# The last chunk of a gated feed-forward layer: gate and up products apart instead of side by side, and four weight remainders on GpSimd

**Trace summary.** One profiled execution on the slowest core, in us unless ns is written; L12 is line 12 of the kernel. 1 busy time (PEld: TensorE's weight loads), 2 busy tenths in 40 slices (PEclk: granted clock), 3 DMA queues, 4 the chain that ended last, 5 costly groups with the idle time before them and its releaser, 6 DMA issues. The chain is left out here.

```text
span 878.7 us, 18013 instructions
## 1 busy us (share of the span) xinstructions
PE 793.3 (90%) x6632; PEld 518.4 (59%) x6632; DVE 687.9 (78%) x1027; ACT 524.5 (60%) x959; POOL 352.7 (40%) x292
## 2 busy tenths in 40 slices
PE   3999999999999999998999998998569978999995
PEld 2863433333333333332388887887458867999884
DVE  5789899999999999995157666568996895555477
ACT  4420688878788888887854335352657634666452
POOL 5430245545753564368210000014784771444300
PEclk9985599999999999999999999999695999999998
DMA  6597022222222222100049000000105223444342
GB/s 236 194 214 269 2 45 53 52 53 53 47 55 54 58 55 59 34 16 16 14 147 183 1 1 13 1 1 21 41 5 229 81 92 78 125 123 124 116 152 72
DMA packets 59510, 69.97 MB, mean 80 GB/s; under 512 B 24768, under 2 KB 46400, under 8 KB 59040
## 3 DMA queue, kind: packets, MB, share of 16 engines
q1 hardware_dynamic: 55272, 58.30, 25.2%
q0 software_dynamic: 3408, 9.38, 3.0%
q10 hardware_dynamic: 744, 1.15, 0.4%
HBM read 40.07 MB, written 26.62 MB: 76 GB/s over the span
## 5 line engine op out<-in xcount | busy, mean ns | idle before, releaser
L680 ACT ACTIVATE probs_t<-psum 128x512 f32<-128x512 f32 x512 | 271.8, 601 | 99.2 <-PE psum L780 97.5
L694 DVE TENSOR_REDUCE row_max<-psum 128x1 f32<-128x1024 f32 x256 | 298.9, 1215 | 9.1 <-PE psum L764 7.5
L621 POOL TENSOR_TENSOR lut_sum<-lut_sum,lut_tmp 128x1080 f32<-128x1080 f32 x60 | 151.9, 2532 | 163.5 <-DVE lut_tmp L719 162.8
L764 PE MATMUL psum<-KS,QS 48*128 48x512 f32 x512 | 191.6, 476 | 18.1 <-DVE row_max L694 15.6
L780 PE MATMUL psum<-QS,KS 50*128 50x512 f32 x512 | 195.3, 472 | 1.2 <-ACT probs_t L680 1.2
L780 PEld LDWEIGHTS psum<-QS,KS 50*128 50x128 f32 x512 | 83.4, 190 | 135.6 <-ACT probs_t L680 127.5
L792 PE MATMUL psum<-probs_t,VS 128*32 128x512 f32 x1024 | 139.6, 618 | 1.0
L764 PEld LDWEIGHTS psum<-KS,QS 48*128 48x128 f32 x512 | 82.7, 201 | 75.2 <-DVE row_max L694 69.9
L2307 POOL DMA_INDIRECT y_rows<-y_slot,ids x39 | 37.4, 960 | 60.9 <-ACT y_slot L2366 60.6
L719 DVE TENSOR_SCALAR lut_tmp<-lut_idx,lut 128x1080 f32<-128x1080 int32 x60 | 48.8, 814 | 10.2 <-POOL lut_sum L621 10.2
L1177 POOL TENSOR_TENSOR rstd<-var_eps,minus_half 128x4 f32<-128x4 f32 x8 | 8.3, 1043 | 101.9 <-DVE var_eps L1172 101.9
(11 more groups left out here) (306 smaller groups left out, 1795.3 us busy)
## 6 DMA issues: line engine op xcount, KB each, us to landing
KS<-k_rows SPq DMA_DIRECT2D x31, 192.0 KB, 4.4
QS<-q_rows SPq DMA_DIRECT2D x31, 192.0 KB, 4.8
x_rows<-zero_rows SPq DMA_DIRECT2D x1, 4992.0 KB, 18.6
x_slot<-x_rows SPq DMA_DIRECT2D x39, 128.0 KB
m_raw<-experts_w SPq DMA_DIRECT2D x2, 2432.0 KB, 12.1
q_rows<-part SPq DMA_DIRECT2D x8, 512.0 KB, 8.7
y_token<-y_rows SPq DMA_DIRECT2D x8, 512.0 KB, 7.9
x_tok<-x SPq DMA_DIRECT2D x4, 512.0 KB, 7.7
```

The costliest lines, as they stand in the source:

```text
L621: nc.gpsimd.tensor_tensor(wsum[:, c % 2, :], wsum[:, c % 2, :], wtmp[:, slot % 2, :], ALU.add).then_inc(lut_add, 1)
L680: nc.scalar.activation(pt[:, k % NPT, :], ring(k)[:], ACT.Exp, scale=float(E) ** -0.5).then_inc(p_ready, 1)
L694: nc.vector.tensor_reduce(mx[:, n % 2, col:col + 1], m.psum[:, 2 * (k % 2):2 * (k % 2) + 2, :], AX_XY, ALU.max).then_inc(max_done, 1)
L764: mm = nc.tensor.matmul(MX[k % 2][h][:], QS[n % NQK][rows(g, NROW), st * P:(st + 1) * P], KS[n % NQK][rows(g, NROW), h * BLK:(h + 1) * BLK ...
```

**Old kernel.**

| what | value |
|---|---|
| median of three runs | 880.48 us (878.92 to 885.33) |
| the profiled execution: its own time, its span | 880.48 us, 878.7 us |
| PE busy | 793.3 us (90%) |
| DVE busy | 687.9 us (78%) |
| ACT busy | 524.5 us (60%) |
| POOL busy | 352.7 us (40%) |

**Task.**

```python
w = lut[idx]                      # idx: (688, 256) gate and up, (256, 688) down
gate = einsum('bsh,oh->bso', x, lut[gate_idx])
up   = einsum('bsh,oh->bso', x, lut[up_idx])
h    = silu(gate) * up            # 688 wide
g    = silu(einsum('bsh,oh->bso', h, lut[down_idx]))
x    = x + attention(x) * g
```

**Modification.** The last chunk is done as the others: gate and up with 6 matmuls each in banks of their own, 48 columns wide, and its down products with 3 matmuls each over 48 partitions. ScalarE's additional copy of the last chunk and its semaphore go. The four remainders of the next stage's weights (`wl[1..3]` and `wol1`) move from VectorE, where each is one subtraction of 128 x 512, to GpSimd, where three of them are one subtraction of 128 x 1536 and the fourth one of 128 x 512, both in the second block. The looked-up row is shorter by 32 elements of 4320, so a piece of the table work has 1072 elements instead of 1080.

```diff
-GUW = 2 * FULL + HALF_P + REST
-    m.NLUT = KC * GUW + NI * E
+    m.NLUT = KC * 2 * INTER + NI * E
...
     def ffn_gpsimd(pool):
...
             for i in range(2):
                 inverse_deviation(pool, m, g, i)
+            if g == 0:
+                pool.wait_ge(wh_ready, 4)
+                nc.gpsimd.tensor_tensor(wl[:, 1:4, :, :], raw[:, 2:5, :, :], wh[:, 1:4, :, :], ALU.subtract).then_inc(wl_ready, 1)
+                nc.gpsimd.tensor_tensor(m.wol1[:], raw[:, 5, :, :], m.woh1[:], ALU.subtract).then_inc(wl_ready, 1)
...
     def ffn_scalar(act):
...
-                if c == NI - 1:
-                    nc.scalar.activation(hh[0:n, k % 3, :], hf[up, k % 2, :], ACT.Copy).then_inc(rest_done, 1)
...
     def ffn_vector(dve):
...
-                if (tb, c) in LOW_AT:
-                    j = LOW_AT.index((tb, c))
-                    dve.wait_ge(wh_ready, j + 1)
-                    nc.vector.tensor_tensor(wl[:, 1 + j, :, :] if j < 3 else m.wol1[:], raw[:, 2 + j, :, :],
-                                            wh[:, 1 + j, :, :] if j < 3 else m.woh1[:], ALU.subtract).then_inc(wl_ready, 1)
...
         def up(tb, c):
...
-            if c == NI - 1:
-                i, n = 2 * FULL, HALF_P + REST
-                mm = three(nc, bank[s][0:n, :], [(fh[:, kc, i:i + n], fl[:, kc, i:i + n],
-                                                  m.xTh[:, kc, cols], m.xTl[:, kc, cols]) for kc in range(KC)])
-                mm.then_inc(gu_ps, 1)
-                return
             for w in range(2):
-                i = w * FULL + i0
+                i = w * INTER + i0
                 mm = three(nc, bank[s + w][0:n, :], [(fh[:, kc, i:i + n], fl[:, kc, i:i + n],
                                                       m.xTh[:, kc, cols], m.xTl[:, kc, cols]) for kc in range(KC)])
...
         def down(tb, c):
...
-            if c == NI - 1:
-                pe.wait_ge(rest_done, tb + 1)
...
-                if c < NI - 1:
-                    mm = three(nc, bank[4 + i][:, 0:E], [(hh[:, k % 3, tok], hl[:, k % 3, tok], dh[:, c, :], dl[:, c, :])],
-                               start=(c == 0), stop=False)
-                else:
-                    nc.tensor.matmul(bank[4 + i][:, 0:E], hh[:, k % 3, tok], dl[:, c, :], start=False, stop=False)
-                    mm = nc.tensor.matmul(bank[4 + i][:, 0:E], hh[:, k % 3, tok], dh[:, c, :], start=False, stop=True)
+                mm = three(nc, bank[4 + i][:, 0:E], [(hh[0:n, k % 3, tok], hl[0:n, k % 3, tok],
+                                                      dh[0:n, c, :], dl[0:n, c, :])],
+                           start=(c == 0), stop=(c == NI - 1))
```

More of the change, by code:

```diff
@@ L49 @@
 NI = (INTER + P - 1) // P
-FULL = (NI - 1) * P
-REST = INTER - FULL
-HALF_P = P // 2
-GUW = 2 * FULL + HALF_P + REST
 EPS = 1e-5
@@ L598, in attend_sync @@
         sp.dma_start(lut[:], a["lut"].rearrange("(o s) -> o s", o=1).broadcast_to([P, LUT])).then_inc(lut_in, 16)
-        sp.dma_start(idx[:, 0:KC * GUW].rearrange("p (c n) -> p c n", c=KC),
+        sp.dma_start(idx[:, 0:KC * 2 * INTER].rearrange("p (c n) -> p c n", c=KC),
                      a["gu_idx"].rearrange("(c p) n -> p c n", p=P)).then_inc(idx_in, 16)
-        sp.dma_start(idx[:, KC * GUW:].rearrange("p (c n) -> p c n", c=NI),
+        sp.dma_start(idx[:, KC * 2 * INTER:].rearrange("p (c n) -> p c n", c=NI),
                      a["down_idx"].rearrange("(c p) n -> p c n", p=P)).then_inc(idx_in, 16)
@@ L793, in weigh @@
                                  start=(t == 0), stop=(t == NTT - 1)).then_inc(pv_done, 1)
-        fh = m.fh[:, 0:KC * GUW].rearrange("p (c n) -> p c n", c=KC)
-        fl = m.fl[:, 0:KC * GUW].rearrange("p (c n) -> p c n", c=KC)
+        fh = m.fh[:, 0:KC * 2 * INTER].rearrange("p (c n) -> p c n", c=KC)
+        fl = m.fl[:, 0:KC * 2 * INTER].rearrange("p (c n) -> p c n", c=KC)
         first = slice(0, BLK)
@@ L807, in up_two @@
                 pe.wait_ge(max_done, NG * NST)
-            cols = slice(w * FULL + c * P, w * FULL + (c + 1) * P)
+            cols = slice(w * INTER + c * P, w * INTER + (c + 1) * P)
             for i in (2 * r, 2 * r + 1):
@@ L899, in ffn_stage @@
     NQ = NI + 1
[L900 to L903, removed]
+    fh = m.fh[:, 0:KC * 2 * INTER].rearrange("p (c n) -> p c n", c=KC)
+    fl = m.fl[:, 0:KC * 2 * INTER].rearrange("p (c n) -> p c n", c=KC)
+    dh = m.fh[:, KC * 2 * INTER:].rearrange("p (c n) -> p c n", c=NI)
+    dl = m.fl[:, KC * 2 * INTER:].rearrange("p (c n) -> p c n", c=NI)
     pieces = parts(INTER, P)
-    rest = slice(HALF_P, HALF_P + REST)
-    rest_done = sem("rest_done")
     def gate_out(act, tb):
@@ L953, in ffn_sync @@
         sp.wait_ge(wh_ready, 5)
-        sp.wait_ge(wl_ready, 5)
+        sp.wait_ge(wl_ready, 3)
         sp.wait_ge(wc_ps, 1)
@@ L980, in ffn_scalar @@
                     act.wait_ge(h_done, k - 1)
-                up = rest if c == NI - 1 else slice(0, n)
-                nc.scalar.activation(sg[up, k % 2, :], bank[(tb * NQ + c) % 2 * 2][0:n, :],
+                nc.scalar.activation(sg[0:n, k % 2, :], bank[(tb * NQ + c) % 2 * 2][0:n, :],
                                      ACT.Silu).then_inc(silu_done, 1)
@@ L988, in ffn_scalar @@
                     act.wait_ge(down_done, k - 2)
-                nc.scalar.activation(hh[up, k % 3, :], hf[up, k % 2, :], ACT.Copy).then_inc(hi_done, 1)
-                if c == NI - 1:
-                    nc.scalar.activation(hh[0:n, k % 3, :], hf[up, k % 2, :], ACT.Copy).then_inc(rest_done, 1)
+                nc.scalar.activation(hh[0:n, k % 3, :], hf[0:n, k % 2, :], ACT.Copy).then_inc(hi_done, 1)
                 if tb == 0 and c >= NI - NB:
@@ L1005, in ffn_scalar @@
                 gate_out(act, tb)
-    LOW_AT = [(1, NI - 1), (2, NI - 2), (2, NI - 1), (NB - 1, NI - 2)]
     def ffn_vector(dve):
@@ L1029, in ffn_vector @@
                     dve.wait_ge(hi_done, k - 1)
-                if tb >= 1 and c == 1:
-                    dve.wait_ge(rest_done, tb)
-                s = (tb * NQ + c) % 2 * 2
-                if c < NI - 1:
-                    up, gated, low = slice(0, n), bank[s + 1], hl
-                else:
-                    up, gated, low = rest, bank[s], hh
-                nc.vector.tensor_tensor(hf[up, k % 2, :], gated[up, :], sg[up, k % 2, :], ALU.mult).then_inc(h_done, 1)
+                nc.vector.tensor_tensor(hf[0:n, k % 2, :], bank[(tb * NQ + c) % 2 * 2 + 1][0:n, :],
+                                        sg[0:n, k % 2, :], ALU.mult).then_inc(h_done, 1)
                 dve.wait_ge(hi_done, k + 1)
@@ L1040, in ffn_vector @@
                     dve.wait_ge(down_done, k - 2)
-                nc.vector.tensor_tensor(low[up, k % 3, :], hf[up, k % 2, :], hh[up, k % 3, :],
+                nc.vector.tensor_tensor(hl[0:n, k % 3, :], hf[0:n, k % 2, :], hh[0:n, k % 3, :],
                                         ALU.subtract).then_inc(lo_done, 1)
@@ L1105, in down @@
         def down(tb, c):
+            i0, n = pieces[c]
             k = tb * NI + c
             pe.wait_ge(lo_done, k + 1)
-            if c == NI - 1:
-                pe.wait_ge(rest_done, tb + 1)
             if c == 0 and tb >= 1:
@@ L1690, in turn_b @@
                     pe.wait_ge(m.c_in, 80)
-                    pe.wait_ge(m.wl_ready, 5)
+                    pe.wait_ge(m.wl_ready, 3)
                     pe.wait_ge(m.xb_ready, TPB)
@@ L2690, in gap @@
         return np.zeros((n, v.shape[1]), v.dtype)
-    def no_entry(v, n):
-        return np.full((n, v.shape[1]), LUT, v.dtype)
-    down_idx, gate_idx, up_idx = i["L0_ffn_down_idx"].T, i["L0_ffn_gate_idx"], i["L0_ffn_up_idx"]
-    rest = rows(down_idx[FULL:], no_entry(down_idx, HALF_P - REST))
+    down_idx = i["L0_ffn_down_idx"].T
     def by_part(w, n):
@@ L2723 @@
         cos=cos, sin=sin, cosk=cos_k, sink=sin_k, wo=i["L0_attn_W_O"].T, lut=i["L0_ffn_lut"],
-        gu_idx=rows(gate_idx[:FULL], up_idx[:FULL], gate_idx[FULL:], no_entry(gate_idx, HALF_P - REST), up_idx[FULL:]).T,
-        down_idx=rows(down_idx[:FULL], rest, rest),
+        gu_idx=rows(i["L0_ffn_gate_idx"], i["L0_ffn_up_idx"]).T,
+        down_idx=rows(down_idx, gap(down_idx, NI * P - INTER)),
         wx_t=i["L1_attn_Wx"].T, ww=i["L1_attn_Ww"], wk=i["L1_attn_Wk"], wr=i["L1_attn_Wr"], wv=i["L1_attn_Wv"],
```

**Effect.** Slower: a run takes 0.77% more time than it did.

| | before | changed |
|---|---|---|
| median of 20 runs each | 882.04 us (878.92 to 887.53) | 888.05 us (886.5 to 894.12) |
| profiled execution: own time, span | 880.48, 878.7 us | 885.5, 883.7 us |

The ratio is 1.0077, 95% interval 1.0056 to 1.0097: slower by 6.8 us of 882.04, between 4.9 and 8.5. (The two medians themselves lie 6.0 us apart.)

The account below looks back on a forecast made before the run. TensorE was taken to bound the feed-forward stage: 5.5 us for wide matmuls plus 1.9 us for down products, less 0.7 us of hidden wait, gave +6.7 us, 887 us, range 883.5 to 890.

Parts of the forecast that it names:

- TensorE bounds the stage, and each added matmul costs its distance to the next: Feed-forward stage: TensorE busy 126.4 of 130 us, so added matmuls lengthen it one by one, 7.4 us.
- the 512-column ones at 0.23 us: Gate and up of the last chunk: 6 more matmuls in each of 4 blocks, 24 x 0.23 = 5.5 us.
- the 256-column ones at 0.12 us: Last chunk's down products: 4 more matmuls a block, 16 x 0.12 = 1.9 us.
- a wait that more cover would hide: TensorE's wait for chunk five's low part after six short matmuls disappears: about 0.2 us a block, 0.7 us in all.
- The distances stay the same with 48 contracted rows: Last chunk's down products: 16 added 256-column matmuls priced at the usual 0.12 us between neighbours, 1.9 us.
- GpSimd's subtractions cost TensorE nothing, since VectorE has slack: Four subtractions on nearly idle GpSimd, long before their results are needed; sharing with VectorE should cost TensorE nothing.
- the 4.8 us forecast: Estimated time of the four moved subtractions on GpSimd, 2,048 / 1,080 x 2.5 = 4.8 us.
- its way to the far side: GpSimd's long subtractions slow VectorE until TensorE waits, 891 us; slower by over 1% (889.3 us) had chance 0.16.
- The smaller table pieces count for nothing: Table pieces shrink by 0.7%, but GpSimd mostly waits for VectorE there, so no gain was counted.
- the 1.1 us that the forecast set aside: GpSimd's possible saving from the shorter table pieces, 1.1 of 151.9 us, not counted in the sum.

**Why the prediction held in its number, and where two steps failed.**

The changed kernel is slower by 6.8 us (ratio 1.0077, 1.0056 to 1.0097), 888.05 us; forecast were 887 us and a range of 883.5 to 890. The main cause is what the forecast said: TensorE sets the pace in the feed-forward stage, and it got 40 more matmuls. But two of its steps failed, both to the dear side, and the stage itself grew by 10.1 us and not by 6.7. From the traces, one execution a kernel except before (the stage from the first Silu to the last gate):

| what the kernel has | stage, us | step |
|---|---|---|
| before (two executions) | 101.7, 101.9 | |
| 24 matmuls of 512 and 16 of 256 columns more, 128 contracted rows | 108.3 | +6.6 |
| the same, the last down products over 48 rows | 109.7 | +1.4 |
| the same, four subtractions on GpSimd instead of VectorE: the change | 111.8 | +2.1 |

**TensorE bounds the stage, and each added matmul costs its distance to the next: right.** The forecast was 5.5 us for the 512-column ones at 0.23 us, 1.9 us for the 256-column ones at 0.12 us, less 0.7 us for a wait that more cover would hide: 6.7 us. With 128 rows in every matmul the stage grew by 6.6. The 24 wide matmuls less the hidden wait were 4.8 us (109.7 with all apart, 104.9 with gate and up side by side and three down matmuls), which is 5.5 - 0.7; the two were not measured one by one. Only 48 instead of 112 columns of weights made no matmul shorter: the distance is 0.23 us with either.

**The distances stay the same with 48 contracted rows: wrong, 1.4 us.** The forecast took the down distance from matmuls over 128 rows. Where TensorE goes from 128 rows to 48 and back, four distances a block are longer by about 0.1 us each; with the down products over 128 rows they are usual and the stage takes 108.3 us instead of 109.7. The Trainium skill ("TensorEngine Tiling (Array Packing)", Key Properties) says that a change of the tiling mode drains TensorE. The longer distances on either side of the 48-row matmuls agree with that; that it is a drain no run here shows.

**GpSimd's subtractions cost TensorE nothing, since VectorE has slack: wrong, 2.1 us.** The forecast looked at sums over 130 us, in which VectorE was busy for 65% and GpSimd for 8%. What counted was the place: ScalarE's fourth rounding releases the subtractions (3.50 and 1.34 us, the 4.8 us forecast) just as VectorE begins four normalizing operations, 1.38 us of work, and VectorE has to give the next chunk's product right behind them. They lasted 5.56 us, TensorE waited 1.88. Back on VectorE, where the same subtractions are four times 0.69 us, that group had 1.38 us again and the stage was 2.1 us shorter. The move alone, with gate and up still side by side, made the stage 3.3 us longer. Started after the group, the same subtractions on GpSimd cost nothing (109.8 us), because nothing that TensorE needed at once stood behind them. The forecast named this collision as its way to the far side, for 891 us; it happened.

The Trainium skill ("SBUF — State Buffer", SBUF: two separate sides) says that VectorE and GpSimd share one pair of SBUF ports as an exclusive lock, held for a whole instruction, against which stand VectorE operations in a two-port mode or with two SBUF inputs (the latter if GpSimd's operation reads SBUF, as it does here). The traces agree: the first normalizing operation, which began 0.05 us behind GpSimd's of 3.50 us, lasted 3.61 us instead of 0.41; a difference of two SBUF tensors beside the subtraction took 2.00 instead of 0.69; a product with one input in PSUM kept its 0.69. That the normalizing operation runs in a two-port mode no row shows.

**The smaller table pieces count for nothing: not settled.** From the first to the last exponential, the stretch in which the tables are made, the two executions of before took 348.9 and 348.8 us and the changed kernel 347.8. Two other kernels with the old piece size took 349.8 and 352.2, three with the new one 348.0, 349.8 and 356.3. TensorE's clock fell at different places in this stretch from kernel to kernel, so a gain of about 1 us, the 1.1 us that the forecast set aside, can neither be shown nor ruled out.

**The total agrees with the sum, but not for the reasons of the forecast.** The stage gave 10.1 us, the whole time by its ratio 6.8 (4.9 to 8.5), the two profiled spans 5.0. The low figure of the spans comes from the execution of before that happened to be traced: against its second trace (span 874.4 us) the changed kernel's span is 9.3 us longer and its stage 9.9. What differs between executions is above all TensorE's clock, which falls in different places. One fall, of about 2 us, stood right behind the stage in the first execution of before, and in neither the second nor the changed kernel's.

The mean granted clock of whole executions says more. In 59 of the kernel before it was 0.9333 on average, in 33 of the changed kernel 0.9368. Among those with a mean of up to 0.933, of 0.934 to 0.937 and of 0.938 or more, the changed kernel is slower by 10.0, 8.9 and 9.7 us on average. So beside a like clock it costs about what its stage grew by, and the rest, some 3 us, is a clock that was low for less of the time. That was hardly the draw of 20 executions: three other kernels with gate and up apart had 0.9370 on average in 32 executions, two with gate and up side by side 0.9318 in 19, and on each of the two chips that ran them the kernels with gate and up apart stood above the kernel before. (10 us more at full clock would by themselves raise the mean by only 0.0008, an estimate.) Why the clock is low for less time there stays open. The forecast had no such term, so the agreement of 887 with 888.05 is luck in that part: two missed costs of 3.5 us were offset by some 3 us outside the changed stage.

**What to carry to other kernels.**

Where TensorE sets the pace, price an added matmul by its distance to the next in the trace, and look separately at every place where the number of contracted rows changes, since a half-empty matmul costs as much as a full one and here some 0.2 us more on each side of the group. Work that moves from VectorE to GpSimd is not judged by how idle both are on average: find what releases it, see which VectorE operations with SBUF inputs alone start beside it, and whether TensorE waits for what comes behind them; if so, let it start after them.

**What the runs showed of the hardware.**

The clock fell in the middle of a busy stretch, in attention, in some executions and not in others: between 220 and 250 us in three of the eight traces. Windows of 10 us of the execution with GpSimd's subtractions held back (busy PE, PEld, DVE, ACT, POOL, then granted clock, DMA share, GB/s):

```profile
210.00:220.00 10.00, 9.71 (x64) 3.56 (x64) 10.00 (x12) 8.08 (x16) 4.92 (x6) 1.00 0.04 7
220.00:230.00 10.00, 8.67 (x50) 3.00 (x48) 10.00 (x9) 6.90 (x13) 9.76 (x5) 0.93 0.50 102
230.00:240.00 10.00, 9.98 (x52) 4.00 (x50) 8.01 (x9) 6.63 (x13) 5.20 (x5) 0.73 0.05 9
240.00:250.00 10.00, 9.49 (x62) 3.38 (x64) 10.00 (x12) 8.25 (x16) 4.45 (x3) 1.00 0.42 88
```

The same place in the first execution of before:

```profile
220.00:230.00 10.00, 8.94 (x56) 3.08 (x56) 10.00 (x9) 7.34 (x15) 9.34 (x5) 1.00 0.48 93
230.00:240.00 10.00, 9.31 (x64) 3.23 (x56) 9.96 (x13) 7.78 (x16) 5.13 (x5) 1.00 0.03 5
```

Of the two levels, 2.4 and 1.2 GHz, the mean of 0.73 in the third window says that the lower one was granted for part of it. In the window of 0.93, in which the fall begins, TensorE was busy for 8.67 us of 10 instead of 9.71, and VectorE was busy for all of it. But in the kernel before TensorE was busy for only 8.94 us of the same window, and the clock stayed at 1.00; so what decides it these rows do not show. The two windows hold 50 and 52 matmuls, against 56 and 64 in the kernel before: 18 fewer, which is 2.8 us at 64 in 10 us (an estimate). That execution's clock was lower than before's around 100 and 410 us as well, and its stage began at 446.2 us and not at 438 to 442 as in the others: together such falls can cost as much as the change that was measured here. A change of under 1% in this kernel is therefore read from the changed stage of the traces and from whole executions with a like mean clock; the medians say what is left of it after the clock has had its part.
